# Twice as many identity products in TensorE's planned gaps

## The edit

One constant of the planner is changed: the length it takes for one identity product, from 220 to 116 ns. It divides the gap by it for the number of products, and enters the same length in its simulation of the clock. The 250 ns that are left out of each gap stay. All other steps of TensorE and of the other engines keep their order.

```diff
 WINDOW, SLOW_BELOW, FAST_ABOVE = 3413, 0.7, 0.95
 
-HUM = 220, 250
+HUM = 116, 250
```

## What the kernel has to compute

```python
x = _L0_cond_ref(x, cond, ...)   # attention with normed q and k, MLP 144-576-144
U, _ = jnp.linalg.qr(P)          # L1: P is 144 x 64
R = expm(skew(silu(cond) @ W.T + b))
z = jnp.einsum('btn,nd->btd', x, U)
x = x + jnp.einsum('btd,nd->btn', jnp.einsum('btd,bde->bte', z, R) - z, U)
x = _L2_cond_ref(x, cond, ...)   # attention, MLP
x = _L3_cond_ref(x, cond, ...)   # attention, then
cw = jnp.sum(one_hot(topk_idx) * softmax(topk_logits)[..., None], axis=1)
hmid = gelu(jnp.einsum('tc,ech->eth', xf, w1) + b1[:, None, :])
moe = jnp.einsum('te,etc->tc', cw, jnp.einsum('eth,ehc->etc', hmid, w2) + b2[:, None, :])
```

## The kernel as it stood

| | before |
|---|---|
| median of the timed runs | 1341.59 us |
| the profiled execution's own time | 1340.46 us |
| its span in the trace | 1338.7 us |
| mean granted TensorE clock | 0.972 |
| TensorE matmul busy | 1246.1 us (93%) |
| VectorE busy | 927.7 us (69%) |
| ScalarE busy | 898.5 us (67%) |
| GpSimd busy | 624.5 us (47%) |

### Profiler output for the unedited kernel

The page is one execution under the profiler, slowest core; times in us unless marked ns, Lnnn a source line. Parts: engine busy times, 40 slices in busy tenths (PEclk is TensorE's granted clock), DMA queues, the critical chain, the costliest instruction groups (busy, mean ns, idle before and its releaser), DMA issues. The chain is left out here.

```text
span 1338.7 us, 35778 instructions
## 1 busy us (share of the span) xinstructions
PE 1246.1 (93%) x13172; PEld 1027.3 (77%) x13172; DVE 927.7 (69%) x2757; ACT 898.5 (67%) x1786; POOL 624.5 (47%) x734
## 2 busy tenths in 40 slices
PE   8988999899889999789999998899999999999998
PEld 6567778777767676677777777778888888888897
DVE  6888988888885665778787667876555656564431
ACT  3765777777766656666766667766777677767542
POOL 5784787878685421123332333344434242523431
PEclk9999999899988999889999988999999999999999
DMA  6331111111111202422222222221121221212100
GB/s 191 86 98 35 44 48 53 38 54 55 39 42 41 59 16 72 129 70 66 63 65 62 61 58 62 68 58 48 31 55 34 51 58 36 52 33 61 47 6 27
DMA packets 98066, 76.11 MB, mean 57 GB/s; under 512 B 25536, under 2 KB 83179, under 8 KB 97766
## 3 DMA queue, kind: packets, MB, share of 16 engines
q1 hardware_dynamic: 97894, 73.83, 19.7%
HBM read 43.27 MB, written 28.95 MB: 54 GB/s over the span
## 5 line engine op out<-in xcount | busy, mean ns | idle before, releaser
L1815 PE MATMUL p_B<-s_pC,s_H 128*128 128x144 f32 x1880 | 249.6, 289 | 0.2 <-DVE s_GA L1451 0.2
L1432 DVE TENSOR_REDUCE s_MX<-p_S 128x16 f32<-128x2048 f32 x96 | 219.4, 2286 | 41.1 <-PE p_S L1747 40.2
L1815 PEld LDWEIGHTS p_B<-s_pC,s_H 128*128 128x128 f32 x1880 | 237.7, 191 | 5.0 <-issue 1.8
L1141 ACT ACTIVATE s_Pm<-p_S 128x2048 f32<-128x2048 f32 x96 | 180.3, 1878 | 39.2 <-PE p_S L1761 38.6
L991 POOL TENSOR_TENSOR s_s<-s_s,s_half 128x32 f32<-128x32 f32 x32 | 175.1, 5472 | 19.6 <-DVE s_s L1400 19.2
L1192 ACT ACTIVATE s_H<-p_B,s_pC 128x512 f32<-128x512 f32 x198 | 132.1, 686 | 55.1 <-PE p_B L1681 53.2
L987 POOL TENSOR_TENSOR s_OC<-s_OC,s_RB 72x256 f32<-72x256 f32 x96 | 71.6, 747 | 199.1 <-DMA s_RB<-sums 198.6
L1687 PE MATMUL p_B<-s_eye,s_QK 128*128 128x128 f32 x760 | 114.4, 284 | 6.5 <-DVE s_QK L1419 3.2
L995 POOL TENSOR_TENSOR s_X<-s_X,s_GA 128x144 f32<-128x144 f32 x96 | 49.3, 515 | 118.6 <-DVE s_GA L1451 118.4
L960 POOL TENSOR_SCALAR s_XHA<-s_X,s_MVA,s_VEA 128x48 f32<-128x48 f32 x96 | 53.6, 570 | 108.5 <-PE p_B L1721 107.7
L1687 PEld LDWEIGHTS p_B<-s_eye,s_QK 128*128 128x128 f32 x760 | 87.5, 144 | 21.2 <-issue 6.3
(11 more groups left out here) (330 smaller groups left out, 3045.4 us busy)
## 6 DMA issues: line engine op xcount, KB each, us to landing
heads<-s_OT SPq DMA_DIRECT2D x96, 256.0 KB, 2.2
s_GM<-gates SPq DMA_DIRECT2D x48, 144.0 KB, 3.3
s_GA<-gates SPq DMA_DIRECT2D x96, 72.0 KB, 3.0
s_OC<-heads SPq DMA_DIRECT2D x192, 36.0 KB
s_RB<-sums SPq DMA_DIRECT2D x192, 36.0 KB
s_QT<-s_MS SPq DMA_DIRECT2D x192, 8.0 KB
s_SG<-in_main SPq DMA_DIRECT2D x33, 72.0 KB, 2.1
out<-s_X SPq DMA_DIRECT2D x8, 288.0 KB, 4.5
```

Of the source, the lines that this page charges most:

```text
L1141: e.activation(Pm[n % 2][:, :], bank["s2", i][:, :], ACT.Exp, scale=SCALE).then_inc(SEM["ex"], 1)
L1432: e.tensor_reduce(MX[n % 2][:, :], bank["s1", i][:, :].rearrange("p (h k) -> p h k", h=NH), AX.X, ALU.max, negate=True).then_inc(SEM["mx"], 1)
L1815: ins = e.matmul(bk[:, 256 * i2:256 * i2 + C], hb[0:n, c, 128 * t:128 * t + 128], w2[l][0:n, 5 * x + c, :], start=(c == 0), stop=(c == 4))
```

## Measured

Change in run time: +3.9%.

The changed kernel takes 1391.19 us, the median of 11 runs (1387.88 to 1402.08), against 1341.58 us for the kernel before, the median of 10 runs. The ratio is 1.0387, with a 95% interval of 1.035 to 1.0425: about 50 us slower. Ratios leave out the few runs over 1.5% above the fastest of the same kernel; one of the kernel before, beside the later experiments, took 1965.38 us at a granted clock of 0.55.

The account below looks back on a forecast made before the run. In the stretches with identity products, TensorE with its fixed planned order was taken to bound the kernel. Added products of 65 us, less 15 idle time, 12 later waits and 7 clock, gave +31 us, or 1373 us, range 1350 to 1395.

Parts of the forecast that it names:

- The product is 233 ns long, the constant's 116 ns is a record.: In TensorE's planned gaps: a float32 identity product leaves two records and lasts 233 ns; 116 ns is one record.
- About 280 more products, 65 us of TensorE.: In TensorE's planned gaps: dividing by 116 instead of 220 gives about 280 more products, 280 x 0.233 = 65 us.
- About 15 us go into idle time directly behind the products, and of the rest a quarter, 12 us, disappears in later waits for VectorE and ScalarE: On TensorE: idle time directly behind the products takes about 15 us; later waits absorb 12 of the remaining 50 us.
- The clock gives back 7 us.: In two stretches granted 0.93 and 0.90 of the clock: fewer pauses return some of it, about 7 us.
- Sum: +31 us.: Whole kernel: net 65 - 15 - 12 - 7 = +31 us, or 1373 us.
- The other side: Whole kernel: VectorE sets the pace, fuller TensorE keeps full clock; near 1340 us or slightly below; no separate chance given.

## Afterwards

### Why the time came out as it did

**The main cause of the 50 us** is that the extra identity products hold TensorE beyond the gaps they were meant to fill. The new constant, 116 ns, is the length of one record in the profile, and a float32 product leaves two: the 281 products of the kernel before stand as 562 records. In one group 54 records took 6.29 us, so a product takes 0.233 us and the old 220 ns was right to 6%. The planner put 598 products where there had been 281. With every step in its old order and only the number of products doubled to 562 the kernel took 1373.8 us, a ratio of 1.0254 or 34 us. With 562 fillers at the same places made half as long, transposes of 0.114 us, it took 1336.42 us, a ratio of 0.9979 whose interval (0.9947 to 1.0011) holds 1; so it is the length of the fillers that costs, not their number. **The second cause** is the order of the steps: with the new order and the old number of products it took 1362.53 us, a ratio of 1.0179 or 24 us, and with the new order and short fillers 1360.36 us, 1.0118 or 16 us. The two add up to a little more than was measured for both together.

The clock has a part in both. Work lost to its lower level is (1 - clock) x span, as a mean over the runs: 39 us in the kernel before (23 runs beside the experiments), 26 us with the products doubled in the old order, 51 us with the new order and the old number of products, and 37 us in the changed kernel, which has both. So doubling the products gave back 13 to 14 us in either order, and the new order cost 11 to 12 us. That is half to two thirds of what the order costs; with the new order and short fillers the lost work was the same 51 us.

The forecast was 1373 us, with a range of 1350 to 1395, and 0.62 for slower by over 2%. The measured 1391.19 us lies in the upper part of the range, and only because the range was wide: 16 to 24 us came from a cause that the forecast did not have. Step by step:

- *The product is 233 ns long, the constant's 116 ns is a record.* Right. The half-length fillers show it: at 0.114 us each, twice the number cost nothing.
- *About 280 more products, 65 us of TensorE.* Somewhat low: 317 more, 74 us. With the old order kept there would have been 281; the other 36 came with the new plan.
- *About 15 us go into idle time directly behind the products, and of the rest a quarter, 12 us, disappears in later waits for VectorE and ScalarE.* Too much. Both show as less idle time of TensorE, and together they make 27 us; it fell by 16.4 us with the order kept and by 15.7 us, from 92.6 to 76.9, in the changed kernel. Later waits do take up a little: with the products doubled in the first 52 us alone, the first score pass (the products of queries and keys of one sequence) began 12.9 us late and the kernel ended 10 us late, at 1353.4 us, and TensorE's idle time behind that pass was 2.8 us less. That is near a quarter too, but the 10 us are known only to within 5.
- *The clock gives back 7 us.* Too little for the part that it describes: with the order kept the lost work fell from 39 to 26 us, by 13. In the changed kernel only 2 to 3 us of that are left, since the new order lost 11 again. Without any products the granted clock was 0.918 to 0.927, and the kernel took 1378.21 us.
- *Sum: +31 us.* For the part that it describes, the products in an unchanged order, 34 us were measured. That this is so near is partly luck: idle time took up 11 us less than was put down, and the clock gave back 6 us more.
- *The other side, that VectorE absorbs most of the 50 us and the clock gives back half of its 37.* Not so: idle time fell by 16 us in all, and the clock gave back a third.
- *What was missed:* the order. That all other steps stay in theirs was taken from the description of the change, and it held until about 427 us. Behind that point the planner, whose simulated clock and tile shape also use the constant, had made other lists for all five engines. The cost is seen best from about there to the end: 911.9 us before, and 932.3 us in both kernels that had the new order with the gaps filled once (the old number of products, or twice as many fillers of half the length).

A balance of the two traces, before and changed: 634 more records at 0.1165 us are +73.9 us, idle time -15.7, clock -2.8, which makes +55.4 where the spans differ by 50.7 us; the last 4.7 us are not assigned. The order's cost is no line of its own in this balance, since it shows as idle time that was not saved, as products that the new plan added, and as clock. Over the runs 11 to 12 of the order's 16 to 24 us are clock, as said above; how the rest divides between idle time and products is open. In the traces it lies in one place in all three kernels that have it: the stretch from the 61st to the 79th score pass takes 221 to 226 us in them and 201 to 204 us in the kernels of the old order.

The Trainium skill, page "TensorE: Matmul & The Clock Gate", section "Terms", gives the penalty of the throttle as the throttled time times (1 - K/N), where K/N is the share of the clock that is granted. By that rule the kernel without products loses 62 us more to the clock than the kernel before (99.8 against 37.5 in the two traces), and this case's runs agree: 62 less the 65 us of products that TensorE was spared, with 40 us more idle time, makes 37 us, and by its ratio the kernel is 35 us slower.

### What to carry to other kernels

Take the length of a filler from a whole group in the timeline divided by the number of instructions that were issued, not the number of records: here 54 records were 27 products, and reading them as 54 doubled the filling. A filler that stands in a fixed order is free only as long as it ends before the next step is ready: 12.9 us of delay early in the kernel were still about 10 us at the end. Leaving the fillers out is no way round it: with none the kernel lost 35 us, with twice as many 34 us. A filling a little under the gap was not tried. Where a constant feeds a planner, compare the instruction lists before believing that only one thing changed.

### What the runs showed of the hardware that was not expected

Transposes keep the clock up as products do. With all 562 fillers in the old order turned into transposes of the identity, the granted clock was 0.966 to 0.980 in ten runs, against 0.966 to 0.976 with the 281 products and 0.908 to 0.927 in four runs with none. The Trainium skill, page "TensorE: Matmul & The Clock Gate", section "Part 4: PE-mode transpose", says that the full clock "doesn't engage" for transpose mode, as it does not count as busy in the same way. The runs here differ, if the program's `transpose` is that mode: the filled gaps held float32 transposes and no identity product, and the stretch 0 to 52.8 us of the kernel with the new order and transposes had a granted clock of 1.00, where the kernel without fillers had 0.89 in 0 to 53.3 us:

```profile
0.00:52.80 52.80, 47.36 (x286) 30.74 (x287) 39.02 (x163) 27.18 (x90) 37.79 (x42) 1.00 0.53 153
```

```profile
0.00:53.30 53.30, 33.27 (x109) 15.05 (x109) 33.25 (x144) 22.23 (x75) 33.06 (x41) 0.89 0.51 143
```

A 128x128 float32 product took 0.233 us and two records, a transpose of the same size 0.114 us and one record. The Trainium skill, page "FP8 and Floating Point Precision", section "TensorE Precision Notes", has a true float32 product take four passes through the array; the traces show the factor of two to the transpose and the two records, and no run here shows the single passes.

The clock also moves a trace without any change of the program: the kernel with the new order and the old number of products has the steps of the kernel before until about 427 us, and the same products but for one more, and reached that point 10.4 us later (437.2 against 426.8), after 27.3 us of work lost to the clock against 13.7. Most of the difference is one stretch of 20.5 us at the lower level, 1.2 GHz, where the kernel before had none:

```profile
47.00:67.50 20.50, 20.50 (x104) 8.79 (x103) 12.20 (x48) 9.72 (x25) 9.02 (x7) 0.50 0.14 36
```

A difference of 10 us in one trace is therefore no evidence about a change by itself; the ratios over several runs are.
